# A graph attention and expert kernel: two attention units of the next tile moved into the present step

## The chip, the cores and the metric

The kernel runs on one core of a Trainium2 chip. The metric is the time on the device in microseconds (us), the median of several executions. TensorE (PE) does the matrix products into eight PSUM banks, VectorE (DVE), ScalarE (ACT) and GpSimd (POOL) the rest, and SyncE (SP) issues most transfers. Each engine has its own list of instructions and goes through it in order; the lists meet only at semaphores.

## What is computed

There are N = 1354 tokens of 256 channels. First a graph attention with a positive and a negative softmax, then a feed-forward part with a shared network and routed experts: a token chooses one of two groups, and two of the four experts of that group.

```python
def gnn(inp, adj, W, a, wtrans):                 # inp = layernorm(x)
    h = inp @ W
    e = leaky_relu(h @ a[:F] + (h @ a[F:]).T, 0.2)
    att = softmax(where(adj > 0, e, -1e12), axis=1)
    neg = -softmax(where(adj > 0, -e, -1e12), axis=1)
    return elu(concatenate([att @ inp, neg @ inp], axis=1) @ wtrans)

def ffn(x):                                      # x = layernorm(x + gnn(x)), H = 512
    out = swiglu(x @ shared_in.T) @ shared_out.T + bias
    g = argmax(x @ group_gate.T + group_bias)
    p = softmax(expert_logits[g] + expert_bias[g]);  topv, topi = top_k(p, 2)
    h = swiglu(x @ expert_in.T)                  # one hidden layer for all experts
    return out + sum(topv_i * (h @ expert_out[g, topi_i].T) + expert_out_bias)
```

## The kernel before

Rows of the adjacency matrix (destination tokens) are worked in T = 11 tiles of 124 rows (the last 114). Within a tile the 11 blocks of source tokens form three units of 4, 4 and 3 blocks (`UNITS`). Products are made more exact by splitting each factor into two f16 parts, so most products take two or three matmuls.

The stages of one tile t are spread over the engines.

- **Mask.** SP loads the tile of `adj` into the one buffer `adj_sb` (L476). ScalarE's `mask(t)` makes 0 or -BIG of it in `madj`, also one buffer (Sign at L743, Identity at L745). VectorE's `prepare_*` takes two maxima over `madj` (L1062) and makes two shift columns `mcol`. TensorE turns them into rows (`mrow_part`), ScalarE copies them (`mrow_copy`).
- **Scores.** For unit u: TensorE's `shifts(t, u)` puts mask and shifts into `q_ps`, banks 0 and 1 (L1405). VectorE's `scores(t, u)` adds `ramp` (L1089), made by ScalarE's eleven `ramps(t)` (L796). Then `exps`, `highs` (ScalarE, L801, L806), `lows` (GpSimd, L577, the low f16 part), and `attend(t, u)` on TensorE (L1417, L1418, L1422) into `acc_ps`, banks 2 and 3.
- **Tail.** VectorE's `tail_start`, `tail_middle`, `tail_end` make the ELU and the second layernorm; `elu_part` is ScalarE's, `rstd` GpSimd's part.
- **Feed-forward part of tile f.** `flat_transposes` (TensorE, L1430), `flat_part` (ScalarE, L821, L824), `flat_low` (GpSimd, L581), `gate_logits`, `hidden_shared` (L1454), `hidden_expert` (L1467), then for each of the two networks `tanhs` (L829), `swiglu` (L1182, L1186), `hid_high` (L835, L839), `hid_low`; the routing in `gate_*`, `counts`, `cnt_copy` (L853), `slot_counts`, `slots_from`; `shared_out` (L1494 to L1499) and `add_shared` (L1193).
- **Rows.** GpSimd's `store_rows(f)` (L665) scatters 124 rows of 776 floats (hidden layer, sum so far, weights, key) to the DRAM tensor `slots`, sorted by group.
- **Passes.** `slots` is worked in 12 passes of 128 sorted rows. SP's `sorted_rows(p)` waits until the rows of tile p+2 (at most tile 10) have landed and reads the pass (L487). TensorE: `pass_transposes(p)` (L1512) and `expert_pair(p, q)` for q = 0, 1 (L1536 to L1538); ScalarE: `pass_copy(p)` (L845); VectorE: `add_pair(p, q)`; GpSimd: `store_out(p)`.

Each engine's block has a function `tile(t)` that lists its work on the attention of tile t, the feed-forward part of f = t - 1, and, from t = LEAD = 4 on, pass p = t - 4; `last_tile()` does the feed-forward part of tile 10 and passes 7 to 11. The order within `tile` is written by hand. On TensorE it begins with `shifts(t, 0)` and ends with `attend(t, 2)`, `shared_out(f)`, `mrow_part(t+1)`, `expert_pair(p, 0)`; `pass_transposes(p)` stands just before `attend(t, 2)`. SP's order in the loop is one pass and one adjacency tile in turn:

```python
            for t in range(1, T):
                if t >= LEAD:
                    sorted_rows(t - LEAD)
                if t + 2 < T:
                    sp.wait_ge(madj_sign, t + 2)
                    load_adj(t + 2)
```

## Time and profile before

| | us |
|---|---|
| median of 3 runs (411.92 to 414.88) | 412.8 |
| the profiled execution's own time | 412.98 |
| its span, first to last instruction | 411.3 |
| TensorE busy | 315.1 |
| VectorE busy | 285.3 |
| GpSimd busy | 241.5 |
| ScalarE busy | 219.7 |

The mean granted clock of TensorE is 0.897 of 2.4 GHz. Busy times are sums over the span. A busy TensorE is not TensorE at its peak, since matmuls overlap. In a row of the profile L12 is line 12 of the kernel, "out<-in" names the tensors, and the bracket at the end says how long the engine was idle before and what released it. Everything before about 62 us is the start: loads, the first layernorm, and the value products `v_hi`, `v_lo`.

### The profile page before, as it was taken

To read this page: it belongs to the slowest core of one execution; us is meant where nothing else is said; L and a number is where in the kernel's file an instruction comes from. 1 tells how busy PE (TensorE), PEld (TensorE's weight loads), DVE (VectorE), ACT (ScalarE), POOL (GpSimd) and SP (SyncE) were. 2 spreads that over 40 slices of the span, in tenths; PEclk is the share of its full clock that TensorE was granted. 3 is DMA by queue.
4 is the path that set the end of the run, shared out by engine and by line. 5 is a ranking of instruction groups with operands and counts; after the bars stand their busy time and mean duration, and the time that the engine had idled before them with its cause. 6 is when DMAs were issued, how large, how long until landed. Compare 5 with 4: busy or idle time off the path is not lost.

```text
span 411.3 us, 7294 instructions
## 1 busy us (share of the span) xinstructions
PE 315.1 (77%) x2422; PEld 213.6 (52%) x2422; DVE 285.3 (69%) x721; ACT 219.7 (53%) x407; POOL 241.5 (59%) x375
## 2 busy tenths in 40 slices
PE   1695993783696794979969699698796999584874
PEld 0452471662484762856737467466474585341431
DVE  4869848979787776977787777877878584620221
ACT  2696596673465574685757738557577352210010
POOL 6399365745654645565675756646757477454112
PEclk9989797797698697799999999799998799987998
DMA  8988100450020120231302304013021010214100
GB/s 241 315 184 279 54 0 2 124 182 1 13 90 2 39 67 0 51 94 29 116 14 44 114 16 128 14 37 101 16 50 41 17 61 21 81 35 136 45 13 12
DMA packets 14205, 29.59 MB, mean 72 GB/s; under 512 B 4331, under 2 KB 8337, under 8 KB 14169
## 3 DMA queue, kind: packets, MB, share of 16 engines
q1 hardware_dynamic: 10691, 23.51, 19.5%
q0 software_dynamic: 3472, 5.61, 5.0%
q8 instruction: 20, 0.33, 0.4%
q14 instruction: 16, 0.13, 0.1%
q10 hardware_dynamic: 6, 0.01, 0.0%
HBM read 22.77 MB, written 6.51 MB: 71 GB/s over the span
## 4 chain that ended last, share of the span: by engine, by line
PE 32%; issue 18%; POOL 17%; DVE 13%; ACT 11%; DMA 8%; SPq 1%; POOLq 0%; DVEq 0%; ACTq 0%
PE psum L1454 7%; PE psum L1536 4%; PE psum L1537 4%; PE psum L1538 4%; DMA slots<-tok_row,slot_u 4%; POOL work L577 3%; ACT madj L743 3%; POOL tok_row L589 3%; PE psum L1405 2%; DVE work L1089 2%; DMA stage<-ex_out 2%; PE psum L1422 2%; PE psum L1417 2%; PE psum L1418 2%; POOL h_lo L587 2%
## 5 line engine op out<-in xcount | busy, mean ns | idle before, releaser
L577 POOL TENSOR_TENSOR work<-work 128x992 f16<-128x992 f32 (+3 forms) x33 | 66.4, 2020 | 31.6 <-ACT work L806 31.4
L1417 PE MATMUL psum<-v_hi,work 128*128 128x257 f16 x242 | 54.8, 273 | 0.0
L1418 PE MATMUL psum<-v_lo,work 128*128 128x256 f16 x242 | 54.8, 273 | 0.0
L1062 DVE CUSTOM_DVE_ANT_0 ttr_out<-madj,t_row 128x1354 bf16<-128x1354 bf16 x22 | 39.0, 1774 | 11.8 <-issue 11.8
L1422 PE MATMUL psum<-v_hi,work 128*128 128x257 f16 x242 | 32.7, 276 | 13.4 <-POOL work L577 13.4
L1089 DVE TENSOR_TENSOR work<-psum,ramp 128x496 f32<-128x496 f32 (+3 forms) x66 | 38.1, 618 | 4.8 <-PE psum L1405 4.2
L1212 DVE SCALAR_TENSOR_TENSOR stage<-psum,stage 128x256 f32<-128x256 f32 x24 | 11.6, 482 | 42.9 <-PE psum L1538 36.4
L587 POOL TENSOR_TENSOR h_lo<-hid,h_hi 128x496 f16<-128x496 f32 (+1 forms) x11 | 19.5, 1777 | 32.2 <-ACT h_hi L835 32.1
L1454 PE MATMUL psum<-flat_hi,in_hi 128*128 128x124 f16 (+1 forms) x176 | 36.2, 243 | 1.3 <-POOL flat_lo L581 1.3
L801 ACT ACTIVATE work<-work 128x992 f32<-128x992 f32 (+3 forms) x33 | 31.3, 947 | 10.9 <-DVE work L1089 10.9
L796 ACT ACTIVATE ramp<-s_row,t_ramp 128x124 f32<-128x124 f32 (+1 forms) x121 | 36.1, 382 | 1.7 <-DVE t_ramp L1035 1.7
L1454 PE MATMUL psum<-flat_lo,in_hi 128*128 128x124 f16 (+1 forms) x176 | 36.1, 243 | 0.0
L1454 PE MATMUL psum<-flat_hi,in_lo 128*128 128x124 f16 (+1 forms) x176 | 35.9, 243 | 0.0
L1422 PEld LDWEIGHTS psum<-v_hi,work 128*128 128x128 f16 x242 | 22.9, 97 | 18.7 <-POOL work L577 15.6
L806 ACT ACTIVATE work<-work 128x992 f16<-128x992 f32 (+3 forms) x33 | 31.5, 955 | 1.0
L681 POOL DMA_INDIRECT out<-stage,key_u x12 | 12.9, 1074 | 32.1 <-DVE stage L1215 25.4
L1494 PE MATMUL psum<-so_hi,h_hi 128*128 128x256 f16 x44 | 15.1, 358 | 17.8 <-DVE slot L1202 17.3
L821 ACT ACTIVATE flat<-psum,lnsb 128x128 f32<-128x128 f32 x22 | 8.9, 454 | 33.3 <-PE psum L1430 33.3
L1182 DVE SCALAR_TENSOR_TENSOR gact<-gact,psum 128x512 f32<-128x512 f32 (+2 forms) x22 | 14.9, 677 | 15.0 <-ACT gact L829 14.9
L1417 PEld LDWEIGHTS psum<-v_hi,work 128*128 128x128 f16 x242 | 23.6, 97 | 2.7
L1418 PEld LDWEIGHTS psum<-v_lo,work 128*128 128x128 f16 x242 | 23.6, 97 | 2.5
L1405 PE MATMUL psum<-mrow,madj 128*128 128x248 f16 (+1 forms) x121 | 19.9, 287 | 5.0 <-DVE work L1089 3.1
(240 smaller groups left out, 936.1 us busy)
## 6 DMA issues: line engine op xcount, KB each, us to landing
adj_sb<-adj SPq DMA_DIRECT2D x11, 592.4 KB
stage<-slots SPq DMA_DIRECT2D x12, 388.0 KB, 3.2
stage<-ex_out SPq DMA_DIRECT2D x8, 512.0 KB, 6.0
xall<-x SPq DMA_DIRECT2D x1, 1120.0 KB
xall<-x SPq DMA_DIRECT2D x2, 512.0 KB, 5.1
stage<-sh_in SPq DMA_DIRECT2D x2, 512.0 KB, 10.9
stage<-ex_in SPq DMA_DIRECT2D x2, 512.0 KB, 12.0
adj_sb<-adj SPq DMA_DIRECT2D x10, 63.5 KB
```

The source lines that it names most:

```text
L577: nc.gpsimd.tensor_tensor(scored(p_lo[:, u], t, u), scored(prob[:, u % 2], t, u), scored(p_hi[:, u], t, u), ALU.subtract).then_inc(plo_don ...
L587: nc.gpsimd.tensor_tensor(h_lo[:, :, 0:r], by_chunk(hid, r), h_hi[:, :, 0:r], ALU.subtract).then_inc(hlo_done[w], 1)
L796: nc.scalar.activation(ramp[:, j, 0:r], s_row[:, i], ACT.Relu, bias=t_ramp[:, j:j + 1], scale=1.0 - SLOPE).then_inc(ramp_ready, 1)
L801: nc.scalar.activation(pr, pr, ACT.Exp).then_inc(exp_done, 1)
L806: nc.scalar.activation(scored(p_hi[:, u], t, u), scored(prob[:, u % 2], t, u), ACT.Copy).then_inc(phi_done, 1)
L1062: prep.link(nc.vector.tensor_tensor_reduce(out=ttr_out[:, :], in0=madj[:, 0:N], in1=t_row[:, 0:N], scale=1.0, scalar=-2 * BIG, op0=(ALU.ad ...
L1089: nc.vector.tensor_tensor(o3, q3, ramp[:, j0:j0 + n, 0:rows(t)], ALU.subtract if s else ALU.add).then_inc(z_done, 1)
L1405: ins = mm(q_ps[:, j, :, 0:rows(t)], lhsT=madj[:, (j0 + j) * P:(j0 + j + 1) * P], rhs=mrow[:, :, 0:rows(t)], start=True, stop=True)
L1417: mm(acc_ps[s][:, 0:VW], lhsT=p_hi[:, u, s, i], rhs=v_hi[:, j0 + j, s, 0:VW], start=(j0 + j == 0), stop=False)
L1418: mm(acc_ps[s][:, 0:C], lhsT=p_hi[:, u, s, i], rhs=v_lo[:, j0 + j, s, :], start=False, stop=False)
L1422: ins = mm(acc_ps[s][:, 0:VW], lhsT=p_lo[:, u, s, j * P:(j + 1) * P], rhs=v_hi[:, j0 + j, s, 0:VW], start=False, stop=(j0 + j == T - 1))
L1454: ins = mm(f_ps[2 + half][:, c * P:c * P + rows(t)], lhsT=a[:, 0, k, cols], rhs=b[:, k, 0:rows(t)], start=(n == 0), stop=(n == len(product ...
```

## The change

The functions `tile` and `last_tile` of each engine become `step(t)`, t = 0 to 11, and `last_passes`. A step t does the feed-forward part of f = t - 1 and pass p = t - 4 as before, but of the attention it does scores of unit 2 of tile t and scores of units 0 and 1 of tile t + 1; `attend(t, 0..2)` stay in step t. For that there are two mask buffers (`madj[t % 2]`), each with its own copy of the three rows that a DMA writes, `mask(t+2)` and `mrow_part(t+1)` are in step t, and `prob` alternates over all units. The PSUM banks are dealt anew: counts, slot counts and the mask rows share banks 0 and 1 with `q_ps`; hidden_shared uses banks 4 and 7, hidden_expert 5 and 6; pairs use 6 and 7; shared_out uses 4. Waits change with them. Step 11 also does pass 7's first pair, and the last passes transpose pass p + 1 between the two pairs of p. SP loads the last two weights after adjacency tile 2; its loop stays as it is. Diff, cut to its core:

```diff
-        madj = sb("madj", [P, NP], BF16)
+        madj = [sb(f"madj{n}", [P, NP], BF16) for n in range(2)]
+        HID_BANKS = (0, 3), (1, 2)
         def pair_bank(p, q):
-            return acc_ps[q] if p >= LOOP_PASSES and (p - LOOP_PASSES) % 2 == 0 else f_ps[1 + 2 * q]
+            return acc_ps[q] if p > LOOP_PASSES and (p - LOOP_PASSES) % 2 == 1 else f_ps[2 + q]
# SP, before its loop
-            for n in range(STAGES, len(weights)):
+            for n in range(STAGES, 2 * STAGES):
...
             load_adj(2)
+            for n in range(2 * STAGES, len(weights)):
+                load_weight(n)
# GpSimd
+            def step(t):
+                f, p = t - 1, t - LEAD
+                if 0 < t < T:
+                    lows(t, 1)
+                if f >= 0:
+                    rstd(f)
+                    flat_low(f)
+                if p >= 1:
+                    store_out(p - 1)
+                if t < T:
+                    lows(t, 2)
...
+                if f >= 0:
+                    group_of(f)
+                    hid_low(f, 0)
+                    slots_of(f)
+                    row_keys_of(f)
+                    if 2 <= f < T - 1:
+                        choose(f - 2)
+                    hid_low(f, 1)
+                    store_rows(f)
+                if t + 1 < T:
+                    lows(t + 1, 0)
# ScalarE (mask(1) stands before step 0)
             def mask(t):
+                m = madj[t % 2]
                 act.wait_ge(adj_in, (t + 1) * 32)
-                after(act, q_ready, NU * t)
+                after(act, q_ready, NU * (t - 1))
+            def step(t):
...
+                if t + 1 < T:
+                    ramps(t + 1, 0, UNITS[2][0])
+                if f >= 0:
+                    elu_part(f)
+                if t + 2 < T:
+                    mask(t + 2)
+                if t == 0:
+                    weight_hi(6)
+                    weight_hi(7)
...
+                if p >= 0:
+                    pass_copy(p)
+                if f >= 0:
+                    flat_part(f)
+                if t < T:
+                    exps(t, 2)
+                    highs(t, 2)
+                if t + 1 < T:
+                    ramps(t + 1, UNITS[2][0], T)
...
+                if t + 1 < T:
+                    mrow_copy(t + 1)
+                if f >= 0:
+                    tanhs(f, 0)
+                    route_exp(f)
+                    hid_high(f, 0)
                     cnt_copy(f)
+                    tanhs(f, 1)
+                if t + 1 < T:
+                    exps(t + 1, 0)
+                if f >= 0:
+                    hid_high(f, 1)
+                if t + 1 < T:
+                    highs(t + 1, 0)
+                    exps(t + 1, 1)
+                    highs(t + 1, 1)
# VectorE
+            def step(t):
+                f, p = t - 1, t - LEAD
+                if f >= 0:
+                    tail_start(f)
+                    tail_middle(f)
+                if p >= 1:
+                    add_pair(p - 1, 1)
+                if f >= 0:
+                    tail_end(f)
...
+                if t < T:
+                    scores(t, 2)
+                if t + 1 < T:
+                    prepare_start(t + 1)
+                    prepare_max(t + 1, 0)
+                    prepare_max(t + 1, 1)
+                    prepare_shift(t + 1)
...
+                if f >= 0:
+                    gate_start(f)
+                    gate(f)
+                    gate_counts(f)
+                    swiglu(f, 0)
+                    gate_weights(f)
+                    slots_from(f)
...
+                if t + 1 < T:
+                    scores(t + 1, 0)
+                if f >= 0:
+                    swiglu(f, 1)
...
+                if 0 <= p < LOOP_PASSES:
+                    add_pair(p, 0)
+                if f >= 0:
+                    add_shared(f)
+                if t + 1 < T:
+                    scores(t + 1, 1)
# TensorE
             def shifts(t, u):
                 pe.wait_ge(mrow_ready, t + 1)
                 after(pe, z_done, 2 * (NU * t + u))
+                if u == 0:
+                    after(pe, cnt_copied, t - 1)
+                    after(pe, slot_done, t - 1)
             def expert_pair(p, q, first_col):
-                if p < LOOP_PASSES:
-                    pe.wait_ge((hid_done[1], so_used)[q], p + LEAD)
+                if p <= LOOP_PASSES:
+                    pe.wait_ge(hid_done[1 - q], p + LEAD - (1 if p == LOOP_PASSES and q == 0 else 0))
+            def step(t):
+                f, p = t - 1, t - LEAD
+                if t < T:
+                    shifts(t, 2)
+                if p >= 1:
+                    expert_pair(p - 1, 1, group_col[p - 1])
+                if t < T:
+                    attend(t, 0)
+                if p >= 0:
+                    pass_transposes(p)
+                if f >= 0:
+                    flat_transposes(f)
+                if t < T:
+                    attend(t, 1)
...
+                if f >= 0:
+                    gate_logits(f)
+                    hidden_shared(f)
+                if t + 1 < T:
                     mrow_part(t + 1)
+                if f >= 0:
+                    hidden_expert(f)
+                    counts(f)
+                if t + 1 < T:
+                    shifts(t + 1, 0)
...
+                if 0 <= p < LOOP_PASSES:
+                    group_col[p] = pass_group(p)
+                    expert_pair(p, 0, group_col[p])
...
+                if f >= 0:
+                    shared_out(f)
+                if t + 1 < T:
+                    shifts(t + 1, 1)
...
+                if t < T:
+                    attend(t, 2)
+                if t == 0:
+                    st_row(s_rest_ps[:, 0:512], 0, 1, T)
+                    st_row(s_rest_ps[:, 512:], 0, 2, T).then_inc(s_mm, 1)
+            def last_passes():
+                expert_pair(LOOP_PASSES, 1, group_col[LOOP_PASSES])
+                ahead = LOOP_PASSES + 1
+                pass_transposes(ahead)
+                for p in range(ahead, PASSES):
                     col = pass_group(p)
                     expert_pair(p, 0, col)
+                    if p + 1 < PASSES:
+                        pass_transposes(p + 1)
                     expert_pair(p, 1, col)
```

## Rows read from the trace of the kernel before

**Rows 1.** Windows, steady tile: stretch, length, busy by engine, PEclk, DMA, GB/s.

```profile
213.70:240.70 27.00, 23.38 (x194) 16.44 (x193) 20.79 (x57) 16.94 (x32) 17.36 (x26) 0.94 0.21 60
```

**Rows 2.** Timeline, VectorE: first instruction of a tail (start us, us, ...).

```profile
100.88 0.17 DVE L1098 RECIPROCAL stat<-psum 128x1 f32<-128x1 f32 x1 [0.24 <-issue]
...
156.10 0.16 DVE L1098 RECIPROCAL stat<-psum 128x1 f32<-128x1 f32 x1
...
341.89 0.17 DVE L1098 RECIPROCAL stat<-psum 128x1 f32<-128x1 f32 x1 [3.06 <-PE psum L1422]
```

**Rows 3.** Timeline, GpSimd's scatter of rows and the issues of SP.

```profile
214.62 1.44 POOL L665 DMA_INDIRECT slots<-tok_row,slot_u  x1 [0.37 <-issue]
...
224.76 0.37 SPq L487 DMA_DIRECT2D stage<-slots  x1
225.59 0.79 SPq L476 DMA_DIRECT2D adj_sb<-adj  x2
```

**Rows 4.** Line 665: issue of the scatter to landing, eleven times.

```profile
DMA to landing us min/median/max: 5.6/9.3/9.5
```

**Rows 5.** Page, part 6, DMA issues: KB each, median us to landing.

```profile
stage<-slots SPq DMA_DIRECT2D x12, 388.0 KB, 3.2
```

**Rows 6.** Windows of 1 us behind the adjacency issue, same columns.

```profile
230.00:231.00 1.00, 1.00 (x15) 0.93 (x14) 0.97 (x2) 0.00 (x0) 0.18 (x1) 1.00 0.11 33
```

**Rows 7.** Timeline, ScalarE, the steady tile.

```profile
215.23 0.81 ACT L821 ACTIVATE flat<-psum,lnsb 128x128 f32<-128x128 f32 x2 [2.97 <-PE psum L1430]
...
222.35 0.56 ACT L829 ACTIVATE gact<-psum 128x496 f32<-128x496 f32 x1
224.22 1.33 ACT L743 ACTIVATE madj<-adj_sb 124x1354 bf16<-124x1354 f32 x1 [1.31 <-PE psum L1405]
...
226.92 0.60 ACT L835 ACTIVATE h_hi<-hid 128x496 f16<-128x496 f32 x1
...
229.47 0.27 ACT L853 ACTIVATE cnt_t<-psum 128x128 f16<-128x128 f16 x1
...
231.65 3.27 ACT L796 ACTIVATE ramp<-s_row,t_ramp 128x124 f32<-128x124 f32 x11
```

**Rows 8.** Timelines, GpSimd (first row) and VectorE, the steady tile.

```profile
216.58 0.67 POOL L581 TENSOR_TENSOR flat_lo<-flat,flat_hi 128x256 f16<-128x256 f32 x1 [0.52 <-ACT flat_hi L824]
...
218.80 1.24 DVE L1089 TENSOR_TENSOR work<-psum,ramp 128x496 f32<-128x496 f32 x2
...
223.73 0.67 DVE L1186 SCALAR_TENSOR_TENSOR hid<-psum,gact 128x496 f32<-128x496 f32 x1
...
227.05 1.57 DVE L1062 CUSTOM_DVE_ANT_0 ttr_out<-madj,t_row 128x1354 bf16<-128x1354 bf16 x1 [0.95 <-issue]
```

**Rows 9.** Timeline, TensorE, the steady tile.

```profile
217.62 0.59 PE L1405 MATMUL psum<-mrow,madj 128*128 128x248 f16 x4
...
229.88 0.61 PE L1512 MATMUL psum<-ident_h,stage 128*128 128x128 f16 x8 [0.43 <-ACT cnt_t L853]
...
235.99 0.37 PE L1494 MATMUL psum<-so_hi,h_hi 128*128 128x256 f16 x1 [0.66 <-DVE slot L1202]
...
238.42 0.38 PE L1536 MATMUL psum<-ew,wt_hi 128*128 x1
```

**Rows 10.** Chain that ended last, in order of time: start us, us, what.

```profile
138.32 4.58 PE psum L1454 x48
...
218.56 2.61 PE psum L1454 x48
...
364.04 0.44 DVE tok_row L1193
...
365.40 5.56 DMA slots<-tok_row,slot_u
...
392.10 1.03 ACT wt_hi L845
...
399.29 1.03 ACT wt_lo L845
```

More of the change, by code:

```diff
@@ L727, in _ @@
             lows(0, 1)
-            lows(0, 2)
-            weight_split(BY_POOL[-2])
-            rstd(0)
-            sort_start()
-            for t in range(1, T):
-                tile(t)
-            last_tile()
+            for t in range(T + 1):
+                step(t)
+            last_passes()
         @block.scalar
@@ L877, in tile @@
                     weight_hi(11)
-                exps(t, 1)
-                highs(t, 1)
-                if first:
+                if t == 2:
                     weight_hi(13)
-                route_exp(f)
-                tanhs(f, 0)
-                if more:
-                    mask(t + 1)
-                hid_high(f, 0)
-                if first:
-                    cnt_copy(f)
-                exps(t, 2)
-                highs(t, 2)
-                tanhs(f, 1)
-                if not first:
-                    cnt_copy(f)
@@ L894, in tile @@
-                hid_high(f, 1)
-                if first:
-                    act.wait_ge(rows_done, 3)
-                if more:
-                    ramps(t + 1)
-                if t >= LEAD:
-                    pass_copy(t - LEAD)
-                if more:
-                    mrow_copy(t + 1)
-                elu_part(t)
-            def last_tile():
-                f = T - 1
-                flat_part(f)
-                route_exp(f)
-                tanhs(f, 0)
-                hid_high(f, 0)
-                tanhs(f, 1)
-                hid_high(f, 1)
-                cnt_copy(f)
-                for p in range(LOOP_PASSES, PASSES):
+                if t + 1 < T:
+                    mrow_copy(t + 1)
@@ L946, in _ @@
             highs(0, 1)
-            first_tile()
-            act.wait_ge(ln_scaled, 1)
-            tile(1, True)
-            for t in range(2, T):
-                tile(t, t < T - 1)
-            last_tile()
+            mask(1)
+            for t in range(T + 1):
+                step(t)
+            last_passes()
         @block.vector
@@ L1223, in tile @@
                     weight_lo(6)
                     weight_lo(7)
-                if t > LEAD:
-                    add_pair(t - LEAD - 1, 1)
-                scores(t, 1)
-                if first:
-                    weight_lo(9)
-                gate_start(f)
-                gate(f)
-                swiglu(f, 0)
-                scores(t, 2)
-                gate_end(f)
-                if first:
-                    weight_lo(11)
-                    weight_lo(13)
-                if more:
-                    prepare_start(t + 1)
-                    prepare_max(0)
@@ L1241, in tile @@
-                swiglu(f, 1)
-                if more:
-                    prepare_max(1)
-                    prepare_shift(t + 1)
-                slots_from(f)
-                tail_start(t)
-                add_shared(f)
-                tail_middle(t)
-                tail_end(t)
-                if t >= LEAD:
-                    add_pair(t - LEAD, 0)
-            def last_tile():
-                f = T - 1
-                add_pair(T - LEAD - 1, 1)
-                gate_start(f)
-                gate(f)
-                swiglu(f, 0)
-                gate_end(f)
-                slots_from(f)
-                swiglu(f, 1)
-                add_shared(f)
-                for p in range(LOOP_PASSES, PASSES):
+                if t == T:
+                    add_pair(p, 0)
@@ L1300, in _ @@
             v_low(9)
[L1301 removed]
             v_low(T - 1)
[L1303 to L1317 removed]
+            for t in range(T + 1):
+                step(t)
+            last_passes()
         @block.tensor
@@ L1626, in _ @@
             v_tile(T - 1)
-            shifts(0, 2)
             pe.wait_ge(vl_done, 9)
             pe.wait_ge(pads, 1)
-            attend(0, 0)
-            attend(0, 1)
-            pe.wait_ge(vl_done, T)
-            attend(0, 2)
-            mrow_part(1)
-            for t in range(1, T):
-                tile(t, t < T - 1)
-            last_tile()
+            for t in range(T + 1):
+                step(t)
+            last_passes()
 def kernel(**inputs):
```

279 lines of the change are left out of this document (102 added, 177 removed).

## The prediction, made before the change was run

> **What bounds the kernel now.** I read the windows first, to see whether an engine is full; then the timelines of one steady tile (from 213.6 us) on each engine, to see what stands between two uses of the same wait; then the DMA issues; last the end of the kernel. In a steady tile of 27 us TensorE is busy 23.4, VectorE 20.8, GpSimd 17.4 and ScalarE 16.9 us [rows 1]. So nobody is full, and the tile is a chain of short waits from engine to engine. The first instruction of each tail (the reciprocal, which waits for the last attend unit of its tile) gives the beat: 100.88 for tile 1, 156.10 for tile 3, 341.89 for tile 10 [rows 2]. That is 27.6 us a tile early and 185.8/7 = 26.5 us later; from tile 10's on 411.3 - 341.9 = 69.4 us remain, tile 10's feed-forward part and the last five passes.
>
> The reader should note one long transfer in that beat, because the change moves its reader. Tile f's rows are scattered to DRAM by GpSimd; the issue starts at 214.62, the rows count as landed 9.3 us later (median) [rows 4], and only then SP issues the read of a sorted pass (224.76) and, behind it on the same in-order queue, the next adjacency tile (225.59) [rows 3]. The pass's eight transposes run at 229.88, 15.3 us after the scatter's issue [rows 9]: before, they stand so late in the tile that the transfer is covered. The adjacency load is still moving in the window 230 to 231, at a DMA share of 0.11, so it takes about 4.7 us [rows 6]; before, nobody needs it until the next tile's Sign, a tile after the one at 224.22 [rows 7].
>
> **The change, part by part.** No matmul, activation or vector operation is added or removed in the loop; what is added is one 8 KB DMA and a few memsets for the second mask buffer, in the start, in front of much else (0.5 us at most, and I take 0: the first step waits longer for other things). All the rest is order, so I walk one step through the four new orders. Let S be the end of shared_out of the step before. Step t works on f = t-1, p = t-4.
>
> From S: add_shared, then the issue of store_rows. I take 1.5 us: the last add_shared takes 0.44 at 364.04 and the scatter's issue starts at 365.40 [rows 10]. The rows land 9.3 later [rows 4], S+10.8. SP issues pass p's read at S+11.6 and the adjacency of tile t+2 at S+12.3, after the landing by the gaps of [rows 3]. The rows are in at S+14.9 (the read takes 3.2 [rows 5]) and the adjacency at S+17.0.
>
> TensorE has after S: a shift (0.4), attend(t-1,2) (2.0), a shift (0.3), pair p-1/1 (2.6), attend(t,0) (2.6). (hidden_shared's 48 matmuls of 124 columns take 2.61 at 218.56 [rows 10], 0.054 each; attend's have 257 columns, so 0.11 each, and there are 24 or 18 of them.) It stands at pass_transposes(p) at S+8 and must wait there till S+14.9, with flat_transposes(f) queued behind. That is the first stall. The wait was there before; its cover was half a tile of matmuls, and it is gone.
>
> ScalarE does elu_part, then mask(t+2), then pass_copy and flat_part. Mask(t+2) needs the adjacency load that SP issues behind the pass's read: before, this mask ran one tile later than its load; now it is in the same step. It starts at S+17.0 instead of S+6.8, and holds pass_copy(p), flat_part(f), exps(t,2). That is the second stall, 2 us longer than the first.
>
> What follows is serial, each term from [rows 7 to 10]: mask 2.7 (224.22 to 226.92), to S+19.7; pass_copy 1.0 (392.10), 20.7; flat_part with GpSimd's flat_low 2.0 (215.23 to 217.25), 22.8 with a gap; hidden_shared 2.6 at the full clock (218.56), 25.4; mask row transposed and copied, 0.5; tanh and swiglu 2.05 (222.35 to 224.40) and gaps, 28.2; hid_high 0.6 and cnt_copy 0.27, 29.1; shifts(t+1,0), which now wait for cnt_copy because bank 0 holds the counts, 0.6, 29.7; scores(t+1,0) 1.24, 31.0; swiglu(f,1), now behind those scores, 1.4, 32.4; pair p/0, which waits for it because it shares a bank, 2.6 (two pairs fill the beat of 7.2 at the end with transposes, copy and gap, 1.9), 35.0; shared_out 1.4, 36.4 (it took 2.3 before pair 0 at 238.42, at a slow clock; half of that and a start). So a step takes 36.4 where it took 26.5. VectorE's long part (scores, the two maxima of 1.57 each [rows 8], the gate) is done under the stall and costs nothing; without the stall it would set the end, below.
>
> The clock: with TensorE waiting 7, 3 and 3 us a step it will be granted less. In tile 3 hidden_shared took 4.58 (138.32) instead of 2.61 (218.56) [rows 10]; shared_out took 2.3 (235.99 to 238.3) [rows 9] in the tile whose mean clock was 0.94 [rows 1]. With both slow the step is 39.3. Whether pairs go slow too no row of the loop says; at half speed each is 2.6 more. I take 38.0, nearer the middle.
>
> The Trainium skill (TensorE: Matmul & The Clock Gate, "HAM oscillation") says that gaps while TensorE waits for DMA bring it from 2.4 to 1.2 GHz again and again. By that rule the sum would go by 39.3 a step, not 36.4; the trace agrees as far as hidden_shared's two lengths, 4.58 and 2.61, go [rows 10].
>
> This holds for steps 4 to 8, five of them. Step 9 has no mask left: flat_part follows the rows at S+15.4, 4 us sooner, 32.4 at full clock, 33.7 with clock. Step 10 has no next tile: 30.5, or 31.3. Steps 4 to 10: 190 + 33.7 + 31.3 = 255 us against 185.8.
>
> Before step 4 no pass is read, so neither stall exists. Step 0 pays: ScalarE now does mask(1), mask(2) (2.7 each) and two weight halves ahead of exps(0,2), and the row of sums follows attend(0,2) on TensorE. That is two masks, 8 ramps of 0.3 and the halves, some 11 us by [rows 7], in one line ahead of attend(0,2), which before needed none of them; I walk the first tail to 76.5. In step 1 the line is: the row of sums, 8 ramps, elu_part, mask(3), flat_part, the gate, swiglu, two weight halves on VectorE, scores(2,0), swiglu(0,1), scores(2,1), then tail_start: 30 us, so 106.6 instead of 100.9 [rows 2]. Step 2 has one weight half left and no row of sums, step 3 neither: 26.2 and 25.0 against 27.6, since shared_out no longer waits for slots_from and the mask row is ready early. Tile 3's tail starts at 106.6 + 51.2 = 158 against 156.1. I give this part 4 us either way.
>
> The end, from tile 10's tail: pass 7's rows come at +12.9 and flat_transposes(10) stands behind them, where before it stood ahead of them; then pass_copy, flat_part, pair 7/0, hidden_shared, hidden_expert, shared_out give a scatter issue at +27.0 against 365.4 - 341.9 = 23.5 [rows 2, 10]: +3.5. In exchange the last passes transpose pass p+1 between the two pairs of p: their beat of 7.2 us (392.10 to 399.29) [rows 10] becomes two pairs and transposes, 5.7. Three beats: -4.5. Rest: 68.4.
>
> Sum: 158 + 255 + 68.4 = 481.4 of span; the profiled execution took 412.98 with a span of 411.3, so add 1.7: **483 us**. Its 412.98 is the median of the runs, 412.8, within 0.1%.
>
> **Rivals.** (a) *The rows are no stall.* If the scatter landed within 2.4 us the pass's transposes would run at S+8 without wait. Then VectorE sets the step. The tail's second half waits for elu_part, which now stands behind 8 of the 11 ramps, 2.4 of the 3.27 us in [rows 7]; then pair add, scores, some 6 us of preparing the next mask (two maxima of 1.57 [rows 8] and small operations, an estimate), the gate, swiglu, and the same chain from cnt_copy to shared_out. I walk 30.3 a step: 158 + 5 x 30.3 + 30 + 27 + 68.4 + 1.7 = 436.6. Against it: the landing was never under 5.6 [rows 4]. Chance 0.12. The Trainium skill (DMA: Bandwidth & Descriptors, "Anatomy of one DMA") fits a DMA issued by GpSimd as 2.0 us and the bytes at 436 GB/s, 2.9 us for these 385 KB, an estimate from that page that comes near this case; the trace's 9.3 does not agree, and the measurement decides.
>
> (b) *Only TensorE stalls, not the mask.* If the adjacency came early enough the step is 32.4 to 34: 158 + 6 x 33.4 + 31.3 + 70.1 = 460. It would need SP to issue it ahead of the pass's read; the diff leaves SP's loop in its order. A landing of 5.6 us, the fastest seen (at the end, 365.40 [rows 10]), gives nearly the same: 483 - 7 x 3.7 = 457. Chance 0.15.
>
> (c) *Faster.* The new order gives each wait other work, and the step falls to TensorE's busy 23.4 us in place of 27: 10 x 3.6 = 36 us less, 377. For it: every engine has 3.6 us or more of idle in a tile [rows 1]. Against it: the two stalls above, which are waits of the code. Point of decision: from one shared_out to the next the chain must stay under 26.5 us; rows and mask alone are at S+19.7, and 16.7 of serial work follow, so the rows would have to land 10 us sooner, at once, which no row shows. Chance 0.06, and 0.03 for within 1%.
>
> (d) *All TensorE work at half clock in steps 4 to 10.* 39.3 and a slow pair, 2.6: 41.9 a step, 483 + 7 x 3.9 = 510. Chance 0.1.
>
> **Numbers.** The forecast has 0.54. Its own range is 470 to 496: from full clock (245 for the seven steps, minus 10) to both slow stretches (plus 9), and 4 for the start. The range asked for takes in (b) and the near part of (a) and (d): 446 to 502. One percent, 4 us, is about what a measurement of this kernel tells from no change. Faster 0.06, same 0.03, slower 0.91.
>
> **What would show it.** In the profile of the changed kernel: steps 0 to 3 with a beat of 25 to 27 us, steps 4 to 8 with 36 to 40, the last ones less; in the waits, TensorE's transposes of `stage` (L1512 before) waiting for the DMA some 6 us a time for eight passes, and ScalarE's Sign of the mask waiting for the DMA adj_sb five times, some 10 us each; a granted clock under 0.85 from step 4. The scatter lands in about 9 us. The five last passes follow each other in 5.7 us after the first. It would be wrong if Sign never waits for a DMA, which needs adj_sb loaded before the pass's rows, or if the beat does not rise at the first pass.

## The result, and the profile after

The changed kernel takes 512.29 us (median of 4 runs, 511.48 to 514.39) where the kernel before takes 413.73 beside it: a ratio of 1.2395, 95% interval 1.233 to 1.246. The direction was forecast with 0.91; the 483 us and the range 446 to 502 were both too low. The mean granted clock fell from 0.897 to 0.826, the span is 512.7 us, and the profiled execution carries 31.3 us more of it than the 481.4 forecast.

The beat first: VectorE's timeline of the changed kernel, the first instruction of the tails of tiles 3, 4, 6, 7 and 10 (start us, us).

```profile
161.66 0.17 DVE L1093 RECIPROCAL stat<-psum 128x1 f32<-128x1 f32 x1
...
204.61 0.17 DVE L1093 RECIPROCAL stat<-psum 128x1 f32<-128x1 f32 x1 [0.62 <-PE psum L1414]
...
286.76 0.17 DVE L1093 RECIPROCAL stat<-psum 128x1 f32<-128x1 f32 x1 [0.62 <-PE psum L1414]
...
327.72 0.17 DVE L1093 RECIPROCAL stat<-psum 128x1 f32<-128x1 f32 x1 [0.62 <-PE psum L1414]
...
439.70 0.17 DVE L1093 RECIPROCAL stat<-psum 128x1 f32<-128x1 f32 x1 [1.55 <-PE psum L1414]
```

Against [rows 2]: tile 3's tail is only 5.6 us later than before (161.66 for 156.10), with beats of 27.1 and 25.9 us in steps 2 and 3. From the first pass on a step takes 42.95, then 41.2, 40.95, 40.96, 40.91, and the last two 37.4 and 33.7: 278.0 us where the kernel before takes 185.8. From tile 10's tail to the end it is 73.0 for 69.4.

The waits of the changed kernel (engine, line, what it waited for: us in total, times, longest), and below them the landing of the scatter of L672.

```profile
ACT madj L746 <- DMA adj_sb<-adj: 48.6, 6, 13.1
...
PE psum L1501 <- DMA stage<-slots: 43.2, 9, 10.0
```

```profile
DMA to landing us min/median/max: 5.6/9.3/10.4
```

Both stalls are there. ScalarE's Sign waits for its adjacency tile, 13.1 us in step 4 and 8.3 to 8.8 in steps 5 to 8, and the pass's transposes, [rows 9]'s 229.88 with 0.43 us of idle before them, now wait for their rows: 9.2 us in step 4, 2.2 to 2.5 in steps 5 to 10, 9.9 in step 11 and 10.0 for pass 8. The scatter lands as in [rows 4]; what changed is who waits for it.

One step in the chain that ended last (start us, us, what). The step before it ended, at the end of shared_out, at S = 284.16.

```profile
287.03 4.34 DVE stat L1095
...
295.23 11.35 issue
306.62 0.68 POOL flat_lo L587
307.35 4.14 PE psum L1448 x48
...
314.97 0.60 PE psum L1397 x4
...
317.58 0.70 DVE hid L1183
...
318.40 0.60 PE psum L1523
319.01 0.43 PE psum L1524
...
323.70 0.21 PE psum L1480
```

And the same step in windows (stretch, length, busy PE, PEld, DVE, ACT, POOL, then the granted clock, DMA share, GB/s):

```profile
286.80:295.00 8.20, 5.29 (x30) 3.06 (x28) 7.72 (x13) 4.16 (x11) 4.83 (x4) 0.89 0.20 49
295.00:302.00 7.00, 4.58 (x30) 3.21 (x29) 5.59 (x16) 0.31 (x1) 0.23 (x1) 0.74 0.48 154
302.00:310.00 8.00, 5.84 (x47) 4.93 (x46) 2.96 (x12) 6.88 (x11) 2.45 (x5) 0.71 0.00 0
310.00:318.00 8.00, 4.88 (x46) 3.06 (x43) 5.84 (x13) 3.43 (x8) 5.16 (x14) 0.93 0.05 18
318.00:323.00 5.00, 4.59 (x11) 1.72 (x12) 0.27 (x1) 1.56 (x3) 2.01 (x5) 0.50 0.00 0
323.00:327.70 4.70, 4.70 (x39) 3.84 (x38) 2.65 (x5) 0.57 (x1) 0.98 (x1) 0.90 0.00 0
```

The 11.35 us of "issue" in the chain are GpSimd waiting for flat_part, which stands behind the mask; the chain does not follow the DMA there, the waits above do. Three things are to be seen. From 295 to 302 ScalarE does 0.31 us of work in 7: the mask waits. Hidden_shared takes 4.14 us where [rows 10] have 2.61. And the pair p/0, at 318.40, runs at a granted clock of 0.50, the lower of the two levels (1.2 GHz), with 0.43 us a product; its 12 products take 5.1 us. In step 4 hidden_shared is not slow; the pair is, in every step from 4 to 11.

```profile
185.22 2.77 PE psum L1448 x48
```

### The profile page after: what moved, and what is told of

Its sections match the earlier page's. It is cut to its first block, busy times and chain, and to the rows that moved or that the text cites. A ratio compares the mean times of both kernels' runs of the same rounds, so it can differ in the third digit from the quotient of the medians.

```text
span 512.7 us, 7277 instructions
## 1 busy us (share of the span) xinstructions
PE 349.5 (68%) x2422; PEld 226.2 (44%) x2422; DVE 307.3 (60%) x721; ACT 220.0 (43%) x407; POOL 228.5 (45%) x378
## 4 chain that ended last, share of the span: by engine, by line
PE 29%; DVE 23%; issue 17%; DMA 14%; ACT 11%; POOL 3%; SPq 1%; ACTq 0%; POOLq 0%; DVEq 0%
DMA slots<-tok_row,slot_u 8%; PE psum L1448 5%; PE psum L1523 4%; PE psum L1525 4%; PE psum L1524 4%; DVE stat L1095 3%; DVE work L1084 3%; DVE hid L1183 3%; DVE gact L1179 2%; DMA stage<-slots 2%; DMA adj_sb<-adj 2%; PE psum L1397 2%; PE psum L1409 2%; PE psum L1410 2%; PE psum L1414 1%
## 5 line engine op out<-in xcount | busy, mean ns | idle before, releaser
L1409 PE MATMUL psum<-v_hi,work 128*128 128x257 f16 x242 | 73.1, 330 | 20.2 <-DVE tail_sb L1097 20.2
L583 POOL TENSOR_TENSOR work<-work 128x992 f16<-128x992 f32 (+3 forms) x33 | 64.9, 1983 | 23.6 <-ACT work L810 23.1
L1410 PE MATMUL psum<-v_lo,work 128*128 128x256 f16 x242 | 73.3, 330 | 0.0
L805 ACT ACTIVATE work<-work 128x992 f32<-128x992 f32 (+3 forms) x33 | 31.4, 950 | 67.1 <-DVE work L1084 67.1
L587 POOL TENSOR_TENSOR flat_lo<-flat,flat_hi 128x256 f16<-128x256 f32 x11 | 8.6, 784 | 92.1 <-ACT flat_hi L828 92.1
L1409 PEld LDWEIGHTS psum<-v_hi,work 128*128 128x128 f16 x242 | 28.1, 116 | 30.7 <-issue 23.8
L1414 PE MATMUL psum<-v_hi,work 128*128 128x257 f16 x242 | 38.3, 308 | 4.2 <-POOL work L583 4.2
L1057 DVE CUSTOM_DVE_ANT_0 ttr_out<-madj,t_row 128x1354 bf16<-128x1354 bf16 x22 | 37.4, 1699 | 3.6 <-issue 3.2
L1501 PE MATMUL psum<-ident_h,stage 128*128 128x128 f16 x96 | 8.7, 243 | 43.2 <-DMA stage<-slots 43.2
L672 POOL DMA_INDIRECT slots<-tok_row,slot_u x11 | 15.8, 1439 | 48.3 <-DVE tok_row L1190 44.0
L746 ACT ACTIVATE madj<-adj_sb 124x1354 bf16<-124x1354 f32 x11 | 14.6, 1326 | 48.6 <-DMA adj_sb<-adj 48.6
L1414 PEld LDWEIGHTS psum<-v_hi,work 128*128 128x128 f16 x242 | 27.0, 113 | 12.1 <-POOL work L583 5.0
L1523 PE MATMUL psum<-ew,wt_hi 128*128 x48 | 23.1, 482 | 13.2 <-DVE hid L1183 11.9
L1410 PEld LDWEIGHTS psum<-v_lo,work 128*128 128x128 f16 x242 | 28.5, 118 | 7.2
L810 ACT ACTIVATE work<-work 128x992 f16<-128x992 f32 (+3 forms) x33 | 31.4, 951 | 0.7
```

What stands on the lines that cost most here:

```text
L583: nc.gpsimd.tensor_tensor(scored(p_lo[:, u], t, u), scored(prob[:, (NU * t + u) % 2], t, u), scored(p_hi[:, u], t, u), ALU.subtract).then_ ...
L805: nc.scalar.activation(pr, pr, ACT.Exp).then_inc(exp_done, 1)
L810: nc.scalar.activation(scored(p_hi[:, u], t, u), scored(prob[:, (NU * t + u) % 2], t, u), ACT.Copy).then_inc(phi_done, 1)
L1057: prep.link(nc.vector.tensor_tensor_reduce(out=ttr_out[:, :], in0=madj[t % 2][:, 0:N], in1=t_row[:, 0:N], scale=1.0, scalar=-2 * BIG, op0= ...
L1409: mm(acc_ps[s][:, 0:VW], lhsT=p_hi[:, u, s, i], rhs=v_hi[:, j0 + j, s, 0:VW], start=(j0 + j == 0), stop=False)
L1410: mm(acc_ps[s][:, 0:C], lhsT=p_hi[:, u, s, i], rhs=v_lo[:, j0 + j, s, :], start=False, stop=False)
```

## The experiments

Numbers are medians where a run was timed in rounds and single times otherwise. The kernel before took 409.8 us beside the first four, 413.7 beside the next four and 413.3 beside the last two. The changed kernel was run beside none of the first four, and the kernel before took 4 us less beside them than beside it, so a saving may be up to 5 us less than the difference of the times. Savings are therefore also given in the profiled loop, from tile 3's tail to tile 10's: 278.0 us in the changed kernel. The runs of a single execution carry no interval.

**Each stall alone, then both.** Changed kernel, SP's loop with the mask's read ahead of the pass's:

```diff
-                if t >= LEAD:
-                    sorted_rows(t - LEAD)
                 if t + 2 < T:
                     sp.wait_ge(madj_sign, t + 2)
                     load_adj(t + 2)
+                if t >= LEAD:
+                    sorted_rows(t - LEAD)
```

> The changed kernel with one edit: in SP's loop the adjacency tile t+2 is loaded ahead of the sorted pass, not behind it. Theory (two stalls in a row: the pass's rows on TensorE, then the mask on ScalarE): the Sign of the mask no longer waits for the DMA in steps 4 to 8, TensorE's transposes still do; flat_part starts about 4.2 us sooner in each of the five steps, 512 - 21 = 491 us. Rival (the small VectorE operation of 4.3 us in each tail, held up beside GpSimd's lows, is what stretches a step): no change, 512. Rival (the mask is all of it, the rows are hidden): the step falls below 30 us and the whole under 460.

495.87 us. Changed kernel, the pass's transposes and copy later in the step:

```diff
 # TensorE (pass_transposes removed ahead of flat_transposes for t < 11)
                     counts(f)
+                if 0 <= p < LOOP_PASSES:
+                    pe.wait_ge(hid_done[0], t)
+                    pass_transposes(p)
 # ScalarE (pass_copy removed ahead of flat_part for t < 11)
                     tanhs(f, 1)
+                if 0 <= p < LOOP_PASSES:
+                    pass_copy(p)
```

> The changed kernel with pass_transposes(p) moved on TensorE from ahead of flat_transposes(f) to behind counts(f), and pass_copy(p) on ScalarE from behind the mask to behind the second tanh (steps 4 to 10; step 11 as it was); SP's order unchanged. Theory: TensorE's wait for the pass's rows is gone, but ScalarE's mask still waits for the adjacency, behind which flat_part stands; only pass_copy's 1.0 us leaves the chain in steps 4 to 8, and 4 us in steps 9 and 10, which have no mask: about 499 us. Rival (the rows on TensorE are the whole stall): 5 to 6 us a step less, about 470.

497.01 us. Both moves together:

> Both edits together: adjacency first in SP's loop, pass_transposes and pass_copy late. Theory (either stall alone holds flat_part at nearly the same time, so only both together free the step): no wait for a DMA in steps 4 to 10 on either engine, VectorE sets the step at about 30 us (tail, preparing the mask, gate, swiglu, scores, swiglu, pair, shared_out), 161.7 + 5 x 30.3 + 29 + 27 + 73 + 1.6 = about 444 us, more than the two single savings added, which would give 512 - 21 - 13 = 478. It stays slower than the kernel before, 413. Rival (the new order itself costs nothing, only the DMA waits do): below 413.

466.34 us. The waits of the three, in this order:

```profile
PE psum L1501 <- DMA stage<-slots: 43.1, 9, 9.9
```

```profile
ACT madj L746 <- DMA adj_sb<-adj: 51.3, 6, 13.3
...
PE psum L1503 <- DMA stage<-slots: 20.0, 2, 10.0
```

```profile
PE psum L1503 <- DMA stage<-slots: 20.0, 2, 10.1
ACT madj L746 <- DMA adj_sb<-adj: 1.4, 1, 1.4
```

Each move takes away its own wait and leaves the other's; alone they save 16.4 and 15.3 us, together 45.9 (in the loop 19.9, 17.2 and 46.4: it takes 258.1, 260.9 and 231.6 us), because the two stalls lie mostly beside each other. That shows the two DMA waits as the cause of some 46 of the 99 us, but not of the rest: 444 was expected, the step stays at 34 us with no DMA wait in the loop. The two waits left of the transposes are both behind the loop, for passes 7 and 8 (405.33 and 432.51).

The second run came near its 499 partly by another way than its theory. Steps 9 and 10 give 7.7 us, as expected; most of the rest comes in steps 7 and 8, where the mask still waits some 9 us but the pair runs at the upper level (its first product 0.39 us, not 0.60), as it does in step 4:

```profile
314.75 0.39 PE L1525 MATMUL psum<-ew,wt_lo 128*128 x1 [2.85 <-DVE hid L1185]
```

**The clock.** Changed kernel, with products of 512 columns into a free bank, whose results nobody reads, put where TensorE waits: 12 ahead of attend(t, 0), 8 ahead of the pass's transposes, 12 ahead of pair p/0, in steps 4 to 10.

```diff
                 if 0 <= p < LOOP_PASSES:
+                    pe.wait_ge(hid_done[0], t)
+                    fill(12)
                     group_col[p] = pass_group(p)
                     expert_pair(p, 0, group_col[p])
```

> The changed kernel with matmuls added that compute nothing, into bank 4 while it is free, in steps 4 to 10: 12 ahead of attend(t,0), 8 ahead of pass_transposes, 12 ahead of pair p/0, each of 512 columns. Theory (TensorE's waits lower the clock, and with it hidden_shared takes 4.0 instead of 2.6 us and pair p/0 5.1 instead of 2.6 in each step): granted clock near 1.0 from step 4, both at the short length, 3.9 us a step less, about 487 us although TensorE does more. Rival (the lengths come from the banks or from the weights' reads): 512 or more, with the pair still at 5.1 us.

496.46 us. TensorE's timeline at a pair, and the window around it:

```profile
348.43 2.75 PE L1532 MATMUL psum<-in_hi,ident_h 128*128 128x512 f16 x12
351.44 0.39 PE L1523 MATMUL psum<-ew,wt_hi 128*128 x1 [0.26 <-DVE hid L1183]
...
354.04 0.27 PE L1480 MATMUL psum<-so_hi,h_hi 128*128 128x256 f16 x1
```

```profile
350.00:355.00 5.00, 4.74 (x27) 2.46 (x26) 1.93 (x4) 2.58 (x3) 2.77 (x8) 1.00 0.01 3
```

The pair takes 2.6 us (351.44 to 354.04) at the upper level, with the same VectorE result awaited as before. So its 5.1 us were the clock, and work in TensorE's idle stretches brings the clock back. The wait just ahead of the pair does not decide it alone: it is 2.85 us as well in the row above, at 314.75, where the pair ran at the upper level. The gain is 15.8 us (16.9 in the loop), less than expected: hidden_shared, which was to give 1.4 us a step, keeps its long form, 4.1 to 5.1 us in steps 4 to 8. The idle stretch ahead of its logits was not filled. In the run with both moves, without the DMA waits, it takes 2.8 us in every step; its window there:

```profile
276.18:278.95 2.77, 2.77 (x51) 2.77 (x52) 2.55 (x11) 0.49 (x2) 1.84 (x4) 1.00 0.01 3
```

So hidden_shared's part of the clock came with the DMA waits. The pair's did not: without them it still falls to the lower level in steps 4 to 9.

**What was left: VectorE standing still beside GpSimd.** In the run with both moves the tail's operation of two columns takes 4.33 us:

```profile
262.74 4.33 DVE L1097 TENSOR_TENSOR stat<-stat,unscale 128x2 f32<-128x2 f32 x1
```

while GpSimd's timeline reads

```profile
262.93 4.11 POOL L583 TENSOR_TENSOR work<-work 128x992 f16<-128x992 f32 x2
```

The one ends at 267.07, the other at 267.04. Next run, GpSimd's lows(t+1, 0) ahead of the scatter:

```diff
                     hid_low(f, 1)
-                    store_rows(f)
                 if t + 1 < T:
                     lows(t + 1, 0)
+                if f >= 0:
+                    store_rows(f)
```

> The kernel with both moves (the mask's read ahead of the pass's, the pass's transposes and copy later in the step), and GpSimd's lows(t+1, 0) ahead of the scatter instead of behind it. In the run with both moves VectorE's tail starts at 262.74 with an operation of 2 columns that takes 4.33 us, and GpSimd's two lows of 992 columns run from 262.93 for 4.11 us; the step is 34 us. Theory A (the chain of waits sets the step, and this operation is on it, slowed by what GpSimd does beside it): with one of the two lows gone from there the operation takes about 2.2 us, the step falls by 2.2, and steps 4 to 10 give 7 x 2.2 = 15: about 451 us. Rival B (the operation is long for a reason of its own, such as what it waits for in its input): it stays at 4.3 and the time at 466. Rival C (lows is now late for the scatter, which waits 2 us more, so the rows land later and a wait for them comes back): 466 to 475.

448.45 us, 17.9 less (16.4 in the loop, which takes 215.2). The same operation, here L1098, over 250 to 290 us:

```profile
L1098 DVE TENSOR_TENSOR stat<-stat,unscale x2: 160/160/160, 253.0 to 285.5; 128x2 f32<-128x2 f32 x2
```

It went from 4.33 to 0.16 us, not to the 2.2 expected, since the other lows now starts only after it. But the cost partly moved on: z of L1146, two operations, takes 2.52 us at 265.40 and ends at 267.92, with GpSimd's third lows (266.27, 1.61 us) ending at 267.88. In steps 5, 6, 8, 9 and 10 it is the comparison behind z, L1152, that takes 2.1 to 2.2 us in place of 0.2.

**Two more orders**, ScalarE's elu_part ahead of the eight ramps and VectorE's swiglu(f, 1) ahead of scores(t+1, 0):

> The run before this one, and two more orders: ScalarE's elu of the tile's hidden layer ahead of the eight ramps of the next tile, and VectorE's swiglu(f, 1) ahead of scores(t+1, 0). In the run with both moves the pair p/0 starts after an idle 2.85 us of TensorE that ended with hid of L1185, and its 12 products take 5.1 us at the lower clock. Theory A (the wait in front of the pair costs itself and the clock): the pair starts behind the shifts, at the higher clock, and takes 2.6 us, so 2.85 + 2.5 less, of which scores, now 1.5 us later, gives back some in front of the next attention; elu ahead of the ramps gives some 1.5 more. 3 to 6 us less a step, 7 steps: 20 to 40 less than the run before, 410 to 430 us. Rival B (scores 1.5 us later is what the next attention waits for, and the wait and the lower clock move to there): within 5 us of the run before.

438.15 us, 10.3 less, where 20 to 40 were expected (12.1 in the loop; the two moves were not tried apart). In the step shown the idle time in front of the pair went from 2.85 to 1.23 us; its clock did not come back, in this step and in five of the other six. TensorE ahead of the pair, just before it, and in it (windows):

```profile
264.00:268.90 4.90, 1.63 (x15) 0.98 (x15) 3.95 (x14) 2.18 (x4) 2.17 (x6) 0.91 0.00 0
268.00:268.90 0.90, 0.00 (x0) 0.00 (x0) 0.87 (x3) 0.26 (x1) 0.66 (x4) 0.51 0.00 0
268.90:274.20 5.30, 5.27 (x13) 2.02 (x14) 1.05 (x2) 2.47 (x3) 4.36 (x10) 0.50 0.02 3
```

Shortening the one wait that I had named was not enough: TensorE is busy 1.63 of the 4.9 us ahead of the pair, with four short waits in them (0.98, 1.05, 0.40 and 1.23 us).

**Pass 7 out of the way of tile 10**, its transposes, copy, first pair and add behind shared_out(10):

> The run before this one, with the work of pass 7 in the last step (its transposes, first pair, copy and add) behind shared_out of tile 10 instead of ahead of it. In the changed kernel those transposes end 12.4 us behind the start of that step, with the scatter of tile 10, the last one, issued at +31.0, where the kernel before issues it at +27.0. Theory A (tile 10's rows are what the last passes wait for, and pass 7 stands ahead of them): the scatter comes 3 to 6 us earlier, and since pass 7's pairs are now done while it lands, the time falls by 3 to 6 us against the run before. Rival B (pass 7's work, now behind, is what the last passes queue behind): no change within 1.5 us.

425.10 us, 13.1 less, more than expected. GpSimd's last scatter, in the run before and in this one:

```profile
394.59 1.24 POOL L672 DMA_INDIRECT slots<-tok_row,slot_u  x1 [1.01 <-POOL tok_row L595]
```

```profile
381.98 1.25 POOL L672 DMA_INDIRECT slots<-tok_row,slot_u  x1 [1.01 <-POOL tok_row L595]
```

It is issued 12.6 us earlier, 10.8 of them counted from tile 10's tail (363.53 and 361.72): the whole wait for pass 7's rows (10.1 us) had stood ahead of tile 10's feed-forward part, and not only the pass's own work. The +27.0 that the expectation gives the kernel before is the forecast's; that kernel issues its last scatter at +23.5.

**GpSimd's third lows behind group_of(f):**

> The changed kernel with all the orders so far (425 us), and GpSimd's lows(t, 2), 744 columns, behind group_of(f) instead of ahead of it. In the run with all the orders z of L1146, 2 operations of 4 columns, takes 2.52 us from 260.73 and ends 263.25 as GpSimd's lows (261.60 + 1.61 = 263.21) does; beside nothing it takes 0.39. Theory A (the same standing still): z is short, and swiglu(f, 0) behind it starts up to 2 us earlier; the step, 29.3 there, falls by 1 to 2, over seven steps 7 to 14 less: 411 to 418 us, level with the kernel before or up to 1% slower. Rival B (the standing still moves to the operations behind z, since lows now runs beside these): within 3 us of 425.

415.76 us, 9.3 less, a ratio of 1.0066 to the kernel before (1.0042 to 1.0089). The line z over the whole kernel (ns min/median/max), first with lows ahead, then behind:

```profile
L1146 DVE TENSOR_SCALAR z<-gl,pen x22: 217/229/2379, 95.2 to 369.8; 128x4 f32<-128x4 f32 x22
```

```profile
L1147 DVE TENSOR_SCALAR z<-gl,pen x22: 216/227/268, 96.2 to 361.3; 128x4 f32<-128x4 f32 x22
```

The longest z goes from 2.38 to 0.27 us, but from step 5 on z was long in one step only, at 260.73. In the others the comparison behind it was, in the run before:

```profile
L1152 DVE TENSOR_TENSOR cmp_gt<-z x11: 214/240/2232, 97.0 to 370.2; 128x64 f32<-128x64 f32 x11
```

Now it takes 0.22 at most, so each of steps 5 to 10 is rid of some 2 us of standing still. A part comes back as rival B has it: in four or five steps two small operations behind swiglu take 0.8 and 1.1 us in place of 0.16. The loop is 10.7 us shorter (201.4 and 190.6), of which the pair's clock has up to 2.7.

Here the change is 0.7% behind the kernel before, and no better: the loop takes 190.6 us for 185.8, the start is longer by 6 us (tile 3's tail at 162.35 for 156.10), the end shorter by 8 (61.4 for 69.4).

**The kernel before, with the changed one's end.** What the change does better is its end, so it was put alone into the kernel before (pass 7's transposes behind shared_out(10); then):

```diff
                     expert_pair(p, 0, col)
+                    if LOOP_PASSES < p < PASSES - 1:
+                        pass_transposes(p + 1)
                     expert_pair(p, 1, col)
```

> The kernel before the change, with the last passes in another order: pass 7's transposes behind shared_out of tile 10, and in the last passes the transposes of pass p+1 between the two pairs of pass p. Theory A, from its trace: the last three beats are 7.2 us, of which the copy of the transposed rows stands in front of each pair; the changed kernel, which puts the transposes ahead, has beats of 5.6; three beats by 1.5 give 4.4, and pass 7 out of the way of tile 10's scatter up to 3.2 more: 7.6 us less, about 405 us for 413. If only the first part counts, 408 to 409. Rival B (the last passes are bound by the reads of their rows or by the adds, not by the copy): within 1.5 us of the kernel before.

405.24 us, ratio 0.979 (0.976 to 0.983), as theory A has it. Its last three transposes in the chain are 5.63 us apart, where [rows 10] have 7.2:

```profile
378.78 0.45 PE psum L1512 x8
...
384.41 0.45 PE psum L1512 x8
...
390.04 0.45 PE psum L1512 x8
```

**GpSimd's order in the kernel before**, on top of that:

```diff
-                if t > LEAD:
-                    store_out(t - LEAD - 1)
                 lows(t, 2)
                 hid_low(f, 1)
+                if t > LEAD:
+                    store_out(t - LEAD - 1)
```

> The kernel before the change with its last passes in the other order (405 us), and one more order in GpSimd's tile: lows(t, 2) and hid_low(f, 1) ahead of the store of the finished rows instead of behind it. In the trace of the kernel before, stat of L1070, one element a partition, takes 1.43 us from 259.70 and ends at 261.13, just as GpSimd's lows of L577 ends (259.17 + 1.94 = 261.11), and stat of L1072 takes 1.01 and ends at 262.24 as GpSimd's L589 does (261.07 + 1.15 = 262.22). The same operations take 0.18 and 0.16 where GpSimd does nothing of the kind beside them. Theory A (a VectorE operation on two SBUF tiles stands still while GpSimd works on two SBUF tiles, and these two stand on the path to the shifts of the next tile): with lows some 2.5 us earlier both are short, and the step falls by up to 2.1 us; over nine steps up to 19, of which other waits take a part back: 388 to 400 us. Rival B (TensorE's queue, nearly full in these 27 us, is what sets the step): within 2 us of 405.

400.77 us, ratio 0.972 (0.965 to 0.980), just above theory A's 388 to 400. Its four runs were 397.8, 398.0, 403.5 and 403.7, where the run before it had 404.3 to 405.3, so its gain on that run, 4.5 us by the medians, is loose. The profiled one is one of the two short ones, with a span of 396.1. VectorE's two operations are

```profile
254.26 0.99 DVE L1070 TENSOR_TENSOR stat<-stat,st_col 128x1 f32<-128x1 f32 x1
...
255.35 0.16 DVE L1072 SCALAR_TENSOR_TENSOR stat<-stat 128x2 f32<-128x2 f32 x1
```

where the kernel before has

```profile
259.70 1.43 DVE L1070 TENSOR_TENSOR stat<-stat,st_col 128x1 f32<-128x1 f32 x1
...
261.23 1.01 DVE L1072 SCALAR_TENSOR_TENSOR stat<-stat 128x2 f32<-128x2 f32 x1
```

1.3 us of standing still are gone in a step. That the step is shorter by them is not shown. The windows of two steps of the run before, then of one of this run:

```profile
183.24:209.41 26.17, 22.16 (x193) 15.95 (x193) 20.83 (x58) 18.29 (x35) 17.10 (x26) 1.00 0.21 63
209.41:236.81 27.40, 23.63 (x193) 16.61 (x193) 20.95 (x59) 16.93 (x33) 17.39 (x27) 0.94 0.22 60
```

```profile
203.78:229.83 26.05, 21.99 (x193) 15.99 (x193) 19.51 (x58) 16.95 (x33) 17.68 (x26) 1.00 0.21 63
```

At the full clock the step took 26.2 us with the two operations long, and takes 26.05 with them short. Only steps with a mean granted clock of 0.94 took 27.4. Here two steps at 0.93 take 26.1 and 26.2, so the edit may have hidden what the lower clock costs, but the clock and the standing still were not told apart. Besides, the edit begins with tile 5, and tile 4's tail already comes 4.3 us sooner (178.96 for 183.24); from there to the end it is 217.1 us for 220.4. So of the profiled 7.5 us only 3.3 can be the edit's. All four runs are below every run of the kernel before (409.8 and up): this version beats both kernels.

## Why the prediction was right and where it was wrong

- **The two stalls: right in place and in when they end, wrong in how long TensorE waits.** For S = 284.16 the walk put the pass's transposes at S+14.9, the mask's Sign at S+17.0, flat_low's end at S+22.8. Measured: 299.43 (S+15.3), 301.69 (S+17.5), 307.30 (S+23.1). The scatter's issue, S+1.5, came at S+1.6. The runs with one and with both moves show that these are two waits beside each other; (b), one stall only, is excluded, and so are (a) and (c). But TensorE was to stand at the transposes from S+8 and wait some 6 us. It gets there at S+12.8 and waits 2.4 us, since attend(t, 0) had to wait 2.9 us for VectorE's tail (L1097, held up by the 4.3 us of L1095) and then ran for the most part at the lower clock. The walk has neither; both were covered by the DMA.
- **The clock term: the step that failed.** I took 38.0 us a step, a 36.4 at full clock with 1.6 for the clock, with the sentence "Whether pairs go slow too no row of the loop says". They do. From flat_low's end on, by the walk and by the trace: hidden_shared ends at S+25.4 and S+27.3; shifts end at 29.7 and 31.4; swiglu(f, 1) at 32.4 and 34.1; the pair at 35.0 and 39.4; shared_out at 36.4 and 41.0. So hidden_shared cost 1.5 more, the pair 2.5 more, the rest moved with them by half a microsecond, and the step is 41. That comes near rival (d), "41.9 a step", given 0.1; that its 510 us lie so near 512.3 is in part luck, as its loop is 4 us too long and start and end, which it shares with the forecast, 8 us too short. The steps were short by 3.4 us on average for five steps (207.0 for 190), and by 3.7 and 2.4 in steps 9 and 10: 23 of the 31.3 us. The filler run shows the pair's part as clock, in every step; hidden_shared is slow in steps 5 to 8 only. Step 4, 42.95 us, has it fast, but issues its scatter 1.6 us behind the tail's first instruction (163.28) where later steps issue it 1.0 ahead, which the walk does not have.
- **And a row did say it.** The chain of the kernel before has, a tile later than the one that I read,

```profile
266.18 0.43 PE psum L1536
```

  a pair's product at 0.43 us, twice the 0.22 of the same line at 268.73. One steady tile was read row by row, whose pair ran fast; the next one starts its pair at the lower level, and so does one more of the seven (320.55). I had taken the one tile for all.
- **The tail's first operation, not in the walk at all.** L1095 takes 4.1 to 4.35 us in steps 5 to 10 (0.34 in step 4). It did not lengthen the step of the changed kernel, where the mask's wait covered it, but once the DMA waits were gone it was on the path: without it steps 5 to 9 went from 34.0 to 31.3 us on average. The 30.3 a step of my rival (a), from which the 444 was made, had neither it nor the pair's clock.
- **The start: 3.7 us short.** Beats right, the first walk not: tails 0 and 1 at 78.6 and 108.7 for 76.5 and 106.6, then steps 2 and 3 each 0.9 longer.
- **The end: 4.6 us short** (73.0 for 68.4). The last beats are 5.6 us, as forecast (5.7). The last scatter is issued at +31.0, not +27.0. Pair 7/0 and what follows had again been put at full clock:

```profile
454.44 0.61 PE psum L1523
455.05 0.43 PE psum L1524
...
470.74 5.59 DMA slots<-tok_row,slot_u
```

- **The Trainium skill's sentence on gaps in DMA waits** (TensorE: Matmul & The Clock Gate, "HAM oscillation") was taken in the prediction for hidden_shared and shared_out. The trace agrees for hidden_shared, 4.14 us with the DMA waits and 2.8 without. The pair fell to 0.50 of granted clock behind waits for VectorE, with and without DMA waits in the loop, and shared_out ran near full clock (1.6 us). The Trainium skill's fit of a DMA (DMA: Bandwidth & Descriptors, "Anatomy of one DMA"), an estimate of 2.9 us here, stays far from the 9.3 that the scatter took; the measurement decides.

What stays open: no run shows what decides whether the pair falls to the lower level, which it did behind waits of 1 us and in some steps did not behind one of 2.85. Why the scatter takes 9.3 us in the loop and 5.6 at the end was not tried, nor what in the start makes it 6 us longer (tile 3's tail in the last version of the changed kernel). How much the changed kernel would gain with its pairs at the upper level and both moves made was not measured either.

## What to carry to other kernels

A stage that is moved earlier in an in-order queue takes its waits with it: before a read is moved, look up when its data land and what stands behind the reader on that engine, and behind the read on its DMA queue. Here two reads stood behind one scatter of 9.3 us, and the two waits together cost 46 us, where all the orders tried on top brought no more than level. Then price TensorE's work at the clock that it will have after the new waits, in all its parts, and look through several repetitions of a stage for the slow form before saying that there is none. What is good in a change that loses may be small and separable, like the order of the last passes, which made the kernel before 2% faster.

## What the runs showed of the hardware that was not expected

- A small VectorE operation on tiles in SBUF can be held until the GpSimd operation beside it ends: two columns took 4.33 us beside two lows of 992 columns (4.11), two operations of four columns 2.52 together beside one of 744 (1.61), 64 columns 2.2. In the kernel before, L1070 took 1.43 and L1072 1.01. Without GpSimd's operation there they take 0.16 to 0.36, L1070 0.99. The ends agree within 0.04 us in the three cases read above. A longer one, the tail's sum of 256 columns, took 2.30 us beside a lows of 2.14 in the run at 425 us, and 0.42 (median of 11) in the kernel before. In that same run VectorE's swiglu, one of whose operands is in PSUM, kept its length: 0.69 us at 267.54 beside GpSimd's h_lo (267.00, 1.13 us). It goes the other way too: GpSimd's one column of L683 took 1.65 us at 257.76, where VectorE's maximum over 1354 columns had begun at 257.29, and 0.34 in the changed kernel (307.28).
- The granted clock stays at 1.00 in the first 4 us of a light stretch, TensorE busy 1.63 of them, falls to 0.51 in the idle 0.9 us at its end and is 0.50 in the full stretch after that. The stretch that pays is not the one that was idle.
